# Every projection of a two-stage attention tower as three products of 16-bit parts, with rows, context and expert weights split on GpSimd and ScalarE

## The chip, the cores and the metric

The kernel runs on one core of one Trainium2 chip. The time is device microseconds of one execution, and the median of three runs is compared. PE is TensorE, ACT is ScalarE, DVE is VectorE, POOL is GpSimd, SP is SyncE, which issues most DMAs.

## What is computed

Token ids of 16 sequences of 512 become 256 wide rows, and two attention layers with residuals follow:

```python
h = emb[x] + pe                                        # 16 x 512 x 256
h = h + attn(layernorm(h))                             # stage 1, see below
h = h + moe(layernorm(h))                              # stage 2
# attn: q, v = x @ W.T + b with W = m / norm(V + B A) * (V + B A), k = x @ k_w.T + k_b,
#   16 heads of 16, attention along axis 0, out = ctx @ out_w.T + out_b
# moe: pooled = x.mean(axis=1); top 2 of 8 experts for each sequence from a small MLP
#   q, k, v, o = x @ Wm.T + sum_k gate_k * ((x @ V_k.T) * S_k) @ U_k.T + b
#   16 heads of 16 over the 512 tokens of a sequence
```

## The kernel before

Both stages are the same function, `attention(second)`, which handles 16 items of 512 tokens. In an item the 16 heads form four groups of four (g0 to g3). For a group PE makes scores (L513 or L515, token `s`), ACT their exponents (L684), PE once more the scores in the other order (L523 or L525, token `Ms`) of which DVE takes row maxima (L743 or L745) two groups ahead, and PE the context (L578 or L581, `pv`). Stage 2 has 16 such blocks a group, each of 512 columns. Stage 1 has 4 blocks a group, each of four 128-column matmuls.

Between the blocks stand tokens of other work: `t0`,`t1` turn the normalised rows (L619), `q0`..`k1` and `v0`,`v1` project them for the next item or the one after, `x` turns a group's context (L597; DVE then divides it, L768 and L772), `ct0`,`ct1` turn it back (L606), `o0`,`o1` project it (L645), `wo`,`wv`,`wq`,`wk` make a sequence's weights in stage 2 (POOL `coef`,`uc` L876 and L878, PE L656, DVE adds the main weights, L808), `pl` sums rows for the pooled mean (L665). In stage 1 the rows are also gathered (`pg`, POOL, L887), added to positions (`pa`, POOL, L903), and normalised (`pns` statistics L821, `nm` root on POOL, `pna` L838 for `xn`; `lns`,`lna` the same for the output rows `hnew`). `rb` adds a bias to the residual rows (POOL, L868), `vc` copies values (POOL, L862).

The order is written out by hand. `first_work` and `second_work` list the tokens of a group, `tokens` spreads them over its blocks, and every engine runs its own part of the same list, in order and from its own queue. An engine that waits at one token holds up all that stands behind it in the list. PE writes the projections into two PSUM banks, A and B, and the context turns into a third, T; a bank is free for the next token when its reader is done. Score and maximum tiles have two banks each, so PE is at most two blocks ahead of ACT and DVE.

All projection, turn and expert operands are float32 here, scores float16.

Of the kernel before, what the change touches and what calls it, by code (L numbers as in the profile page):

```python
# [22 lines left out]
P = 128  # L23
# [15 lines left out]

PARTS = dict(q=(0, 0, 1), k=(0, 1, 0))  # L40
# [20 lines left out]
class Phase:  # L61
# [30 lines left out]
    def first_work(self, n, g):  # L92

        items, late, roots = [], [], self.roots(n)
        if g == 0:
# [6 lines left out]
            if n >= 1:  # L102
                items += [("ct1", n - 1, 0), ("o0", n - 1, 0), ("o1", n - 1, 0)]
                late.append(("st", n - 1, 0))
        if g == 1:
            if have(n + 1):
                items += [("q1", n + 1, 0), ("k1", n + 1, 0)]
# [3 lines left out]
        if g == 2:  # L111
            if have(n + 1):
                items += [("sw", n + 1, 1), ("v0", n + 1, 0), ("v1", n + 1, 0)]
            items += [("pna", n + 2, 0)] if have(n + 2) else []
            late += [("rs", n, 0), ("rb", n, 0)]
        if g == 3:
            if have(n + 3):
                items.append(("pg", n + 3, 0))
                late.append(("pa", n + 3, 0))
            items.append(("ct0", n, 0))  # L120
            if n >= 1:
                items.append(("lna", n - 1, 0))
            if have(n + 2):
                items += [("t0", n + 2, 0), ("t1", n + 2, 0)]
# [3 lines left out]
            if have(n + 2):  # L128
                items += [(x, n + 2, 0) for x in ("q0", "k0")]
# [4 lines left out]
    def second_work(self, n, g):  # L134
# [9 lines left out]
        if g == 1:  # L144
# [12 lines left out]
        if g == 3:  # L157
            items.append(("ct0", n, 0))
            if have(n + 1):
                items += [("v0", n + 1, 0), ("v1", n + 1, 0)]  # L160
                late += [("vc", n + 1, i) for i in range(3)]
            if have(n + 2):
                items += [(x, n + 2, 0) for x in ("t0", "t1", "wq", "wk")]
        return items, late

    def tokens(self, n):

        if n == -1:
            prepare = lambda m: ([(x, m, 0) for x in ("prep", "pg", "pa", "ps", "pns")] + self.roots(m - 2)
                                 + [(x, m, 0) for x in ("pna", "t0", "t1")]  # L170
                                 + [(x, m, 0) for x in ("wq", "wk", "wv")[:3 - m] if self.second])
# [7 lines left out]
        if n == ITEMS:  # L179
            out = [("pv", n - 1, (3, self.steps - 1)), ("x", n - 1, 3), ("ct1", n - 1, 0), ("o0", n - 1, 0), ("o1", n - 1, 0)]  # L180
            if not self.second:
                out += [("lns", n - 1, 0)] + self.roots(n) + [("lna", n - 1, 0), ("pl", n - 1, 0)]
            return in_two(out) + [("st", n - 1, 0), ("s2", n - 1, 0)]
        out = []
        for g in range(GROUPS):
# [4 lines left out]
            turned = [("x", *before)] if have(before[0]) else []  # L190
# [50 lines left out]
def tower(nc, ctx, io, out):  # L241
# [8 lines left out]
    xn_dram = dram("xn_rows", [SEQ * BATCH, D], F32)  # L250
# [11 lines left out]
    hnT = sb("hnT", [P, KC, TOK], F32)  # L262
    ctxS = sb("ctxS", [P, TOK], F32)
    ctxn = sb("ctxn", [P, NT, D], F32)
    ctxT = sb("ctxT", [P, KC, TOK], F32)
    res = sb("res", [P, NT, D], F32)
    hout = sb("hout", [P, NT, D], F32)
    hnew = sb("hnew", [P, NT, D], F32)
    part = {(a, c, i): sb(f"part_{a}{c}{i}", [P, TOK], F16) for a in "qk" for c in range(2) for i in range(2)}
    W = {a: sb(f"w_{a}", [P, KC, D], F32) for a in "qkvo"}  # L270
# [898 lines left out]
```

## Time and profile before

| | |
|---|---|
| median of three runs | 1954.32 us (1951.69 to 1956.36) |
| the profiled execution | 1949.93 us, its span 1948.0 us |
| busy: PE, DVE, ACT, POOL | 1684.4, 1344.8, 1050.3, 380.4 us |
| stage 1, window 104 to 735 us | 631.0 us, PE busy 533.28 |
| stage 2, window 835 to 1912 us | 1077.0 us, PE busy 1047.16 |

Busy times are shares of one span of 1948.0 us. The two windows are the steady loops of the two stages; setup, the fill of each stage, and the gating between the stages are the rest.

### The profile page before, as it was taken

What the parts mean: (1) busy time and instruction counts of PE and PEld (TensorE: products, weight loads), DVE (VectorE), ACT (ScalarE), POOL (GpSimd) and SP (SyncE); (2) the same over time, 40 slices, a digit from 0 to 9 for tenths busy, and PEclk for the clock granted to TensorE, in tenths of its full rate; (3) what the DMA queues carried; (4) which work ended last, traced back from release to release, by engine and by line L of the source; (5) the groups of instructions that cost most, each with busy time, mean ns of one, the idle gap of its engine ahead of it and who ended that gap; (6) DMA issues with size and microseconds to landing.
All of it is one profiled execution on the core that took longest, in us unless ns stands there. A gap on an engine that the chain in (4) does not pass through costs nothing.

```text
span 1948.0 us, 38480 instructions
## 1 busy us (share of the span) xinstructions
PE 1684.4 (86%) x11671; PEld 761.4 (39%) x11671; DVE 1344.8 (69%) x2737; ACT 1050.3 (54%) x1692; POOL 380.4 (20%) x796
## 2 busy tenths in 40 slices
PE   1478888888888873689999999999999999999997
PEld 0245555555555542223333333333333333333332
DVE  3277776777766753577777777777777777777782
ACT  0144444444444441056666766667666666666675
POOL 3243233323333121101111101101111111110110
PEclk9779899898998996789999999999999999999999
DMA  4344545545554421212222222122112221222111
GB/s 116 103 154 150 168 148 158 157 143 162 158 150 151 131 93 41 86 44 64 65 70 68 73 71 66 58 79 73 60 62 73 68 70 58 67 73 78 54 45 33
DMA packets 173743, 182.27 MB, mean 94 GB/s; under 512 B 21184, under 2 KB 165480, under 8 KB 173680
## 3 DMA queue, kind: packets, MB, share of 16 engines
q1 hardware_dynamic: 169072, 172.02, 28.4%
q0 software_dynamic: 3072, 8.39, 1.6%
q10 hardware_dynamic: 1536, 1.05, 0.2%
q8 instruction: 36, 0.59, 0.1%
q14 instruction: 27, 0.22, 0.0%
HBM read 96.20 MB, written 83.89 MB: 92 GB/s over the span
## 4 chain that ended last, share of the span: by engine, by line
PE 42%; DVE 9%; issue 4%; ACT 3%; DMA 0%; DVEq 0%; SPq 0%; ACTq 0%
PE ctxp L578 10%; PE sc L513 9%; DVE mf L743 7%; PE bankB L630 3%; PE bankA L630 3%; PE mx L523 3%; PE bankB L645 3%; PE bankA L645 3%; ACT prob L684 2%; PE bankT L597 1%; PE bankB L656 1%; PE bankA L656 1%; ACT part_k L699 1%; DVE mrow L762 1%; PE bankA L619 1%
## 5 line engine op out<-in xcount | busy, mean ns | idle before, releaser
L684 ACT ACTIVATE prob<-sc,expscale_f 128x512 f32<-128x512 f32 x1024 | 669.5, 688 | 362.4 <-PE sc L513 337.6
L743 DVE TENSOR_REDUCE mf<-mx 128x1 f32<-128x512 f32 x1024 | 663.4, 681 | 113.4 <-PE mx L523 111.6
L523 PE MATMUL mx<-kstack,qstack 56*128 56x512 f16 x1024 | 378.0, 394 | 19.3 <-DVE mf L743 12.1
L513 PE MATMUL sc<-qstack,kstack 58*128 58x512 f16 x1024 | 367.3, 387 | 24.4 <-ACT prob L684 18.3
L684 ACT ACTIVATE prob<-sc,expscale_a 128x512 f32<-128x512 f32 x256 | 171.1, 687 | 231.3 <-PE sc L515 196.3
L578 PE MATMUL ctxp<-prob,vp 128*32 128x512 f32 x2048 | 276.1, 611 | 0.8 <-ACT prob L684 0.8
L513 PEld LDWEIGHTS sc<-qstack,kstack 58*128 58x128 f16 x1024 | 86.3, 93 | 350.4 <-ACT prob L684 211.1
L745 DVE TENSOR_REDUCE mf<-mx 128x4 f32<-128x512 f32 x256 | 170.4, 676 | 18.8 <-PE mx L525 18.2
L862 POOL COPY vp<-vs 128x64 f32<-128x64 f32 x512 | 93.1, 234 | 435.0 <-DVE vs L788 340.9
L868 POOL TENSOR_TENSOR res<-res,bias_fo 128x1024 f32<-128x1024 f32 x16 | 37.7, 2355 | 584.5 <-DMA res<-h_rows 584.5
L630 PE MATMUL bankA<-hnT,w_q 128*128 128x512 f32 x256 | 141.5, 648 | 2.5 <-ACT hnT L713 1.8
L630 PE MATMUL bankB<-hnT,w_k 128*128 128x512 f32 x256 | 132.2, 620 | 0.0
L597 PE MATMUL bankT<-ident,ctxS 128*128 128x128 f32 x512 | 86.7, 294 | 52.1 <-DVE mrow L762 38.8
L523 PEld LDWEIGHTS mx<-kstack,qstack 56*128 56x128 f16 x1024 | 86.7, 93 | 107.7 <-DVE mf L743 105.4
L515 PE MATMUL sc<-qstack,kstack 58*128 58x128 f16 x1024 | 105.5, 228 | 17.9 <-DVE mf L745 8.9
L525 PE MATMUL mx<-kstack,qstack 56*128 56x128 f16 x1024 | 106.3, 228 | 3.2 <-DVE mf L745 3.1
L515 PEld LDWEIGHTS sc<-qstack,kstack 58*128 58x128 f16 x1024 | 59.9, 98 | 95.8 <-issue 70.4
L597 PEld LDWEIGHTS bankT<-ident,ctxS 128*128 128x128 f32 x512 | 57.8, 147 | 97.7 <-DVE mrow L762 48.0
L692 ACT COPY ctxS<-ctxp 128x512 f32<-128x512 f32 x128 | 75.1, 587 | 30.4 <-PE ctxp L581 27.6
L645 PE MATMUL bankB<-w_o,ctxT 128*128 128x256 f32 x256 | 83.2, 468 | 6.4 <-ACT ctxT L713 5.7
L619 PE MATMUL bankA<-ident,xn 128*128 128x128 f32 x128 | 25.7, 336 | 64.4 <-DVE xn L838 48.6
L887 POOL DMA_INDIRECT emb_t<-in_emb,idx_t x64 | 63.6, 994 | 84.7 <-DMA idx_t<-in_tokens 46.4
(206 smaller groups left out, 2056.2 us busy)
## 6 DMA issues: line engine op xcount, KB each, us to landing
kstack<-k_stack SPq DMA_DIRECT2D x256, 96.0 KB, 2.3
qstack<-q_stack SPq DMA_DIRECT2D x256, 96.0 KB, 2.3
q_stack<-part_q SPq DMA_DIRECT2D x64, 256.0 KB, 2.2
k_stack<-part_k SPq DMA_DIRECT2D x64, 256.0 KB, 2.4
res<-h_rows SPq DMA_DIRECT2D x32, 512.0 KB, 3.8
pe_t<-in_c_pe SPq DMA_DIRECT2D x16, 512.0 KB, 4.2
h_rows<-emb_t SPq DMA_DIRECT2D x16, 512.0 KB, 2.7
q_stack<-part_q SPq DMA_DIRECT2D x64, 128.0 KB, 2.1
```

Source lines behind the costliest of these rows:

```text
L513: return mm(to[:], kstack[rows, g, jj, t * P:(t + 1) * P], qstack[rows, g, jj, :], start=True, stop=True)
L515: return mm(to[:, cols], kstack[rows, g, jj, cols], qstack[rows, g, jj, cols], start=True, stop=True)
L523: return mm(to[:], qstack[rows, g, jj, t * P:(t + 1) * P], kstack[rows, g, jj, :], start=True, stop=True)
L525: return mm(to[:, cols], qstack[rows, g, jj, cols], kstack[rows, g, jj, cols], start=True, stop=True)
L578: last = mm(ctxp[32 * j:32 * j + 32, :], vp[:, step, h, :], prob[:, at + j, :], start=(step == 0), stop=(step == ph.steps - 1))
L597: last = nc.tensor.transpose(bank["T"][:, i * P:(i + 1) * P], ctxS[:, i * P:(i + 1) * P], ident[:])
L630: last = mm(bank[ph.bank_of[kind]][:], W[a][:, kc, c * P:(c + 1) * P], hnT[:, kc, :], start=(kc == 0), stop=(kc == KC - 1))
L645: last = mm(bank[ph.bank_of[kind]][:, piece * D:(piece + 1) * D], src[:, kc, i * P:(i + 1) * P], W[a][:, kc, :], start=(kc == 0), stop=(kc ...
L684: nc.scalar.activation(prob[:, at, :], sc[k % 2][:], ACT.Exp, scale=expscale[fam][:, 0:1]).then_inc(s["exp_done"], 1)
L743: ins = nc.vector.tensor_reduce(mf[:, t, j:j + 1], mx[k % 2][:], AX.X, ALU.max, negate=True)
L745: ins = nc.vector.tensor_reduce(mf[:, :, j], mx[k % 2][:].rearrange("p (i q) -> p i q", i=NT), AX.X, ALU.max, negate=True)
L862: ins = nc.gpsimd.tensor_copy(vp[:, i, g * GH:(g + 1) * GH, 0:HD], vs[:, i, g * 64:(g + 1) * 64].rearrange("p (j e) -> p j e", j=GH))
```

## The change

Every operand of a projection is kept as two float16 parts, a high part and the rest, and a product is the sum of three float16 matmuls (high with high, high with low, low with high). This holds for q, k, v and o in both stages; the expert products stay float32, and the pooled mean is a sum of two products. Weights are scaled by powers of two so that the parts fit (`fit`), and scores and outputs are scaled back with `unfit`: DVE's output add becomes a multiply and add. The turns `t0`,`t1`,`ct0`,`ct1` move eight float16 blocks each, four of each part, in place of four float32 ones.

New work splits the operands. On POOL, `cs` splits each group's context (a cast and a subtraction of 128x256), four times an item in both stages, and `ws` splits each of the four weights of an item in stage 2 (128x512). In stage 1 `xs` and `hs` split the normalised rows: ACT casts 128x1024, POOL subtracts. In setup DVE scales and splits four weights (four more operations of 512 columns and one more scaling than before), and ACT squares two more tensors. In the gating ACT squares 15 tensors, not 8. The normalised rows go to DRAM as pairs of float16, with the same bytes.

The tokens move too. In stage 1 `q1` goes from g1 to g0, ahead of `ct1`; `pna` stands in g2 ahead of `v0` with `xs`; `lna` and `hs` stand at the start of g3, ahead of the gather `pg`; `pl` follows `q0` and `k0`. In stage 2 `wq`,`wk` move to the head of g3, their splits behind `ct0`, and `t0`,`t1` come last; `wso` stands between `wo` and `wv`.

```diff
+PRODUCTS = ((0, 0), (0, 1), (1, 0))
...
@@ first_work
             if n >= 1:
+                items += [("q1", n + 1, 0)] if have(n + 1) else []
                 items += [("ct1", n - 1, 0), ("o0", n - 1, 0), ("o1", n - 1, 0)]
...
         if g == 2:
             if have(n + 1):
                 items += [("sw", n + 1, 1), ("v0", n + 1, 0), ("v1", n + 1, 0)]
-            items += [("pna", n + 2, 0)] if have(n + 2) else []
+            if have(n + 2):
+                items = [("pna", n + 2, 0), ("xs", n + 2, 0)] + items
             late += [("rs", n, 0), ("rb", n, 0)]
         if g == 3:
+            if n >= 1:
+                items += [("lna", n - 1, 0), ("hs", n - 1, 0)]
             if have(n + 3):
                 items.append(("pg", n + 3, 0))
                 late.append(("pa", n + 3, 0))
             items.append(("ct0", n, 0))
-            if n >= 1:
-                items.append(("lna", n - 1, 0))
...
@@ second_work
-            items.append(("wo", n, 0))
+            items += [("wo", n, 0), ("wso", n, 0)]
             if have(n + 1) and n >= 0:
-                items.append(("wv", n + 1, 0))
+                items += [("wv", n + 1, 0), ("wsv", n + 1, 0)]
...
         if g == 3:
+            if have(n + 2):
+                items += [("wq", n + 2, 0), ("wk", n + 2, 0)]
             items.append(("ct0", n, 0))
+            if have(n + 2):
+                items += [("wsq", n + 2, 0), ("wsk", n + 2, 0)]
...
@@ tokens
-            turned = [("x", *before)] if have(before[0]) else []
+            turned = [("x", *before), ("cs", *before)] if have(before[0]) else []
...
@@ ACT
+                def high_rows(src, dst, made, done, freed):
...
+                        nc.scalar.copy(dst[:, :, 0:D], src[:]).then_inc(s[done], 1)
...
@@ POOL
+                def split_context(m, value, g):
...
+                    nc.gpsimd.tensor_copy(ctxh[:, :, cols], ctxn[:, :, cols]).then_inc(s["ctx_high"], 1)
+                    hold(pool, s["ctx_high"], value(lambda m: slot(m, g) + 1))
+                    nc.gpsimd.tensor_tensor(ctxh[:, :, low], ctxn[:, :, cols], ctxh[:, :, cols], ALU.subtract).then_inc(s["ctx_split"], 1)
+
+                def split_weights(a):
+                    def f(m, value, _):
+                        hold(pool, free[ph.bank_of["w" + a]], value(use("w" + a)))
+                        nc.gpsimd.tensor_copy(Wh[a][:, :, 0, :], W[a][:]).then_inc(s["w_high"], 1)
+                        hold(pool, s["w_high"], value(lambda m: split_count(m, a)))
+                        nc.gpsimd.tensor_tensor(Wh[a][:, :, 1, :], W[a][:], Wh[a][:, :, 0, :], ALU.subtract).then_inc(s["w_split"], 1)
+                    return f
+
+                def low_rows(src, dst, made, done):
+                    def f(m, value, _):
+                        hold(pool, s[made], value(lambda m: m + 1))
+                        nc.gpsimd.tensor_tensor(dst[:, :, D:2 * D], src[:], dst[:, :, 0:D], ALU.subtract).then_inc(s[done], 1)
+                    return f
```


**Order on POOL in stage 2.** Before, in one pass of the loop, POOL (`coef` and `uc` are the scaled expert factors, `res` the residual rows):

```order
L876 COPY coef_o<-coef 128x1
...
L878 TENSOR_SCALAR uc_o<-uall_o,coef_o 128x256 [waits f_coef_ready]
...
L876 ISA [waits f_bankA_ready]
L876 COPY coef_v<-coef 128x1
...
L878 TENSOR_SCALAR uc_v<-uall_v,coef_v 128x256 [waits f_coef_ready]
...
L868 TENSOR_TENSOR res<-res,bias_fo 128x1024 [waits f_d_res]
...
L876 COPY coef_q<-coef 128x1
...
L878 TENSOR_SCALAR uc_q<-uall_q,coef_q 128x256 [waits f_coef_ready]
L876 ISA [waits f_bankB_ready]
L876 COPY coef_k<-coef 128x1
...
L878 TENSOR_SCALAR uc_k<-uall_k,coef_k 128x256 [waits f_coef_ready]
```

Of the changed kernel, g1: the two rows of `wh_o` (the split of the o weights) stand between the factors of o and those of v, and the first of them waits for bank B, which DVE frees with the sum of the weights `w_o`.

```order
L918 COPY coef_o<-coef 128x1
...
L920 TENSOR_SCALAR uc_o<-uall_o,coef_o 128x256 [waits f_coef_ready]
...
L945 CAST wh_o<-w_o 128x2x256 [waits f_bankB_free]
L947 TENSOR_TENSOR wh_o<-w_o,wh_o 128x2x256 [waits f_w_high]
L918 ISA [waits f_bankA_ready]
L918 COPY coef_v<-coef 128x1
...
L920 TENSOR_SCALAR uc_v<-uall_v,coef_v 128x256 [waits f_coef_ready]
```

And in g3 of the changed kernel the split of group 2's context stands ahead of the factors of k, where nothing stood between the factors of q and of k before:

```order
L938 CAST ctxh<-ctxn 128x4x64 [waits f_bankT_free,f_bankA_ready]
L940 TENSOR_TENSOR ctxh<-ctxn,ctxh 128x4x64 [waits f_ctx_high]
...
L918 ISA [waits f_bankB_ready]
L918 COPY coef_k<-coef 128x1
...
L920 TENSOR_SCALAR uc_k<-uall_k,coef_k 128x256 [waits f_coef_ready]
```

**Order on PE in stage 2, g3.** Before, at the end of the group, the products of q and of k close the item, far behind the factors that POOL makes for them (`bankA`,`bankB` are the PSUM banks):

```order
L656 MATMUL bankA<-uc_q,vall_q 128x256 [waits f_uc_ready,f_bankA_free]
L513 MATMUL sc<-qstack,kstack 128x512 [waits f_exp_done]
L523 MATMUL mx<-kstack,qstack 128x512 [waits f_max_done]
L578 MATMUL ctxp<-prob,vp 32x512 [waits f_exp_done]
L578 MATMUL ctxp<-prob,vp 32x512 x3
L656 MATMUL bankA<-uc_q,vall_q 128x256
...
L656 MATMUL bankB<-uc_k,vall_k 128x256 [waits f_uc_ready,f_bankB_free]
...
L656 MATMUL bankB<-uc_k,vall_k 128x256
```

In the changed kernel they stand at the head of the group. The first product of k comes two blocks (two pairs of `sc` and `mx`) behind the turn of group 2's context, the split of which is ahead of k's factors on POOL.

```order
L614 MATMUL bankT<-ident,ctxS 128x128 [waits f_ctx_copied,f_bankT_free]
L614 MATMUL bankT<-ident,ctxS 128x128 x3
L530 MATMUL sc<-qstack,kstack 128x512 [waits f_exp_done]
L540 MATMUL mx<-kstack,qstack 128x512 [waits f_max_done]
L530 MATMUL sc<-qstack,kstack 128x512 [waits f_exp_done]
L540 MATMUL mx<-kstack,qstack 128x512 [waits f_max_done]
L682 MATMUL bankB<-uc_k,vall_k 128x256 [waits f_uc_ready,f_bankB_free]
```

**Order on POOL in stage 1, g2 to g3.** Before, the residual add, the gather, the addition of positions and the value copies follow one another (the first `res` row is of g2):

```order
L868 TENSOR_TENSOR res<-res,bias_ao 128x1024 [waits a_d_res]
...
L887 DMA emb_t<-in_emb,idx_t 128x256 [waits a_d_h0]
L887 DMA emb_t<-in_emb,idx_t 128x256 x3
...
L903 TENSOR_TENSOR emb_t<-emb_t,pe_t 128x1024 [waits a_d_x,a_d_pe]
...
L862 COPY vp<-vs 128x4x16 [waits a_pv_done]
L862 COPY vp<-vs 128x4x16 x3
```

Of the changed kernel in the same place: the split of group 2's context and the subtraction for the output rows, `hnewh`, stand between the residual add and the gather.

```order
L910 TENSOR_TENSOR res<-res,bias_ao 128x1024 [waits a_d_res]
...
L938 CAST ctxh<-ctxn 128x4x64 [waits a_bankA_ready]
...
L940 TENSOR_TENSOR ctxh<-ctxn,ctxh 128x4x64 [waits a_ctx_high]
L953 TENSOR_TENSOR hnewh<-hnew,hnewh 128x4x256 [waits a_hnew_high]
...
L929 DMA emb_t<-in_emb,idx_t 128x256 [waits a_d_h0]
L929 DMA emb_t<-in_emb,idx_t 128x256 x3
...
L969 TENSOR_TENSOR emb_t<-emb_t,pe_t 128x1024 [waits a_d_x,a_d_pe]
```

## Rows read from the trace of the kernel before

**Rows 1.** The page, part 1: busy time of each engine.
```profile
PE 1684.4 (86%) x11671; PEld 761.4 (39%) x11671; DVE 1344.8 (69%) x2737; ACT 1050.3 (54%) x1692; POOL 380.4 (20%) x796
```

**Rows 2.** Windows: start:end, length, then busy us of PE, PEld, DVE, ACT, POOL, clock.
```profile
104.00:735.00 631.00, 533.28 (x5640) 341.12 (x5635) 438.73 (x1042) 275.81 (x437) 198.89 (x360) 0.92 0.48 147
...
835.00:1912.00 1077.00, 1047.16 (x5656) 370.09 (x5652) 823.35 (x1480) 733.13 (x1174) 138.26 (x369) 0.99 0.21 66
```

**Rows 3.** Line 868 (POOL residual add): duration ns, first and last start.
```profile
L868 POOL TENSOR_TENSOR res<-res,bias_ao x16: 2357/2378/2539, 126.9 to 718.9; 128x1024 f32<-128x1024 f32 x16
L868 POOL TENSOR_TENSOR res<-res,bias_fo x16: 2347/2354/2365, 872.0 to 1912.8; 128x1024 f32<-128x1024 f32 x16
```

**Rows 4.** Timeline of PE, stage 2: start us, us, what; a projection piece, the next score.
```profile
1122.41 1.12 PE L630 MATMUL bankA<-hnT,w_q 128*128 128x512 f32 x2
1123.47 0.39 PE L513 MATMUL sc<-qstack,kstack 58*128 58x512 f16 x1
```

**Rows 5.** Timeline of PE, stage 2, group 1: experts of o, then of v.
```profile
1142.61 1.07 PE L578 MATMUL ctxp<-prob,vp 128*32 128x512 f32 x8
1143.61 0.70 PE L656 MATMUL bankB<-uc_o,vall_o 128*128 128x256 f32 x2
1144.24 0.39 PE L513 MATMUL sc<-qstack,kstack 58*128 58x512 f16 x1
...
1144.56 0.70 PE L656 MATMUL bankA<-uc_v,vall_v 128*128 128x256 f32 x2
```

**Rows 6.** Timeline of DVE there, and at the context of group 1.
```profile
1144.34 0.69 DVE L808 TENSOR_TENSOR w_o<-bankB,main_o 128x512 f32<-128x512 f32 x1 [0.91 <-PE bankB L656]
...
1154.28 0.42 DVE L772 TENSOR_TENSOR ctxn<-bankT,rden 128x256 f32<-128x256 f32 x1 [0.16 <-DVE rden L768]
```

**Rows 7.** Timeline of POOL, stage 2, group 0: the factors of v.
```profile
1115.75 0.19 POOL L876 COPY coef_v<-coef 128x1 f32 x1
1116.14 0.92 POOL L878 TENSOR_SCALAR uc_v<-uall_v,coef_v 128x256 f32<-128x256 f32 x1 [0.20 <-POOL coef_v L876]
```

**Rows 8.** Timeline of PE, stage 2: the context turn of group 1.
```profile
1153.16 0.66 PE L597 MATMUL bankT<-ident,ctxS 128*128 128x128 f32 x4
1153.74 0.39 PE L513 MATMUL sc<-qstack,kstack 58*128 58x512 f16 x1
```

**Rows 9.** Timeline of POOL, stage 1, from group 3 to the next item.
```profile
327.76 2.46 POOL L868 TENSOR_TENSOR res<-res,bias_ao 128x1024 f32<-128x1024 f32 x1 [9.34 <-DMA res<-h_rows]
331.67 1.11 POOL L887 DMA_INDIRECT emb_t<-in_emb,idx_t  x1 [1.45 <-DVE xn L838]
...
340.72 2.36 POOL L903 TENSOR_TENSOR emb_t<-emb_t,pe_t 128x1024 f32<-128x1024 f32 x1 [4.12 <-DMA emb_t<-in_emb,idx_t]
343.03 2.88 POOL L862 COPY vp<-vs 128x64 f32<-128x64 f32 x16
```

**Rows 10.** Timeline of DVE, stage 1: statistics of the gathered rows.
```profile
345.36 1.39 DVE L821 BATCH_NORM_STATS2 stats_pn<-emb_t 128x6 f32<-128x256 f32 x4
```

**Rows 11.** Timeline of PE, stage 1: context turns of group 3 and of the item.
```profile
331.68 0.66 PE L597 MATMUL bankT<-ident,ctxS 128*128 128x128 f32 x4 [3.06 <-DVE mrow L762]
...
345.50 0.66 PE L606 MATMUL bankA<-ident,ctxn 128*128 128x128 f32 x4 [1.02 <-DVE ctxn L772]
```

**Rows 12.** Line 838 (DVE, normalisation): duration ns min/median/max.
```profile
L838 DVE TENSOR_SCALAR xn<-emb_t,aggr,root x64: 398/404/2598, 44.9 to 656.4; 128x256 f32<-128x256 f32 x64
```

**Rows 13.** Timeline of PE, stage 1: output projection after an idle stretch.
```profile
306.98 3.30 PE L645 MATMUL bankB<-w_o,ctxT 128*128 128x256 f32 x8
310.12 1.89 PE L645 MATMUL bankA<-w_o,ctxT 128*128 128x256 f32 x8
```

**Rows 14.** Timeline of DVE, setup: one scaling of 512 columns.
```profile
27.07 0.48 DVE L430 TENSOR_SCALAR w_k<-w_k,fit_a 128x512 f32<-128x512 f32 x1
```

**Rows 15.** Timeline of ACT, gating: squares of 256 and of 512 columns.
```profile
751.78 0.42 ACT L1100 ACTIVATE spare<-uall_q 128x256 f32<-128x256 f32 x1
...
752.33 0.63 ACT L1100 ACTIVATE spare<-main_q 128x512 f32<-128x512 f32 x1
```

More of the change, by code:

```diff
@@ L106, in first_work @@
             if have(n + 1):
-                items += [("q1", n + 1, 0), ("k1", n + 1, 0)]
+                items += [(x, n + 1, 0) for x in (("k1",) if n >= 1 else ("q1", "k1"))]
             items = ([("lns", n - 1, 0)] if n >= 1 else []) + roots + items
@@ L628, in f @@
                             if c == 0:
-                                read_out(value, kind, "t0", "t1", *(["w" + a] if second else []))
-                        last = mm(bank[ph.bank_of[kind]][:], W[a][:, kc, c * P:(c + 1) * P], hnT[:, kc, :], start=(kc == 0), stop=(kc == KC - 1))
+                                read_out(value, kind, "t0", "t1")
+                                if second:
+                                    pe.wait_ge(s["w_split"], value(lambda m: split_count(m, a)))
+                        for i, (of_w, of_x) in enumerate(PRODUCTS):
+                            last = mm(bank[ph.bank_of[kind]][:], Wh[a][:, kc, of_w, c * P:(c + 1) * P], hnT[:, kc, of_x, :],
+                                      start=(kc == 0 and i == 0), stop=(kc == KC - 1 and i == 2))
                         if kc == KC - 1:
@@ L638, in f @@
                             before_use(pe, value, kind)
-                            if kind == "v0" and second:
-                                read_out(value, kind, "wv")
+                            if half == 0 and second:
+                                pe.wait_ge(s["w_split"], value(lambda m: split_count(m, a)))
                             if kind == "o0":
-                                read_out(value, kind, "ct0", "ct1", *(["wo"] if second else []))
+                                read_out(value, kind, "ct0", "ct1")
                         i = 2 * half + piece
                         for kc in range(KC):
-                            last = mm(bank[ph.bank_of[kind]][:, piece * D:(piece + 1) * D], src[:, kc, i * P:(i + 1) * P], W[a][:, kc, :],
-                                      start=(kc == 0), stop=(kc == KC - 1))
+                            for no, (of_w, of_x) in enumerate(PRODUCTS):
+                                last = mm(bank[ph.bank_of[kind]][:, piece * D:(piece + 1) * D], src[:, kc, of_x, i * P:(i + 1) * P],
+                                          Wh[a][:, kc, of_w, :], start=(kc == 0 and no == 0), stop=(kc == KC - 1 and no == 2))
                         if piece:
```

206 lines of the change are left out of this document (122 added, 84 removed).

## The prediction

> **What bounds the kernel now.** The first view is the page's list of busy times: PE is busy for 86% of the span, DVE for 69%, ACT for 54%, and POOL for only 20% [rows 1]. The second is the table of windows, because the two stages differ. In stage 2 PE works 1047.2 of 1077 us, so every microsecond that it waits is a microsecond of the total. In stage 1 it works 533.3 of 631 us at a mean clock of 0.92, and no engine is full: there the end is set by chains between engines [rows 2]. The third is the line of the residual add, which runs once an item and so gives the pitch: (718.9 - 126.9) / 15 = 39.5 us an item in stage 1, (1912.8 - 872.0) / 15 = 69.4 us in stage 2 [rows 3]. I then read timelines where the change puts new work ahead of something that PE waits for. POOL is the engine to watch: it is idle four fifths of the time, but its queue is in order, and a late arrival there stops PE.
>
> **What it saves.** A projection piece is two float32 matmuls and takes 1.12 us, a float16 matmul of as many columns 0.39 us [rows 4]. If the two stream four units and the one a single unit over a common fixed part, the unit is (1.12 - 0.39) / 3 = 0.24 us, and three float16 matmuls take one unit less than the float32 pair. An item has 16 such pieces (8 for q and k, 8 for v and o, counted in 512 columns), 3.9 us at most. The 256-column matmuls of v and o need one and a half times as many weight loads as now, so I take 3.3 us (2.5 to 3.9). The turns move as many bytes with twice the instructions, and I count them as equal. Nothing else gets shorter on PE.
>
> **What POOL's new work costs.** The trace has no cast and no float16 subtraction on POOL, so these are bounded by its other rows. An addition over 1024 columns takes 2.35 us [rows 3], in proportion 0.6 for 256 columns and 1.2 for 512, and somewhat more with the fixed part. A scaling of 256 takes 0.92 [rows 7]. For the cast, sixteen copies of 64 columns take 2.88 us, 0.18 each [rows 9], so 256 columns lie between 0.18 (all fixed cost) and 0.72 (none); I take 0.4, and 0.6 for 512. One POOL instruction that waits for the one before starts 0.20 us later [rows 7]. So a context split is 0.4 + 0.2 + 0.7 = 1.3 us (0.7 to 2.0), a weight split 0.6 + 0.2 + 1.25 = 2.05 (1.1 to 3.5), a subtraction of 1024 columns 2.35. The Trainium skill (GPSIMD Engine Reference, 4.1 Engine selection) advises VectorE for elementwise work, since two-input operations on GpSimd take about twice as long there; the 2.35 us against VectorE's 0.69 for 512 columns agree. By that page alone a cast would run at line rate, which is within the bounds above.
>
> **Stage 2, the first new wait (`wv`).** Before, the factors of v were made on POOL right behind those of o, some 28 us before PE asked for them (1116.14 against 1144.56) [rows 5, 7]. Now the split of the o weights stands between, and it waits for DVE's sum `w_o`, which needs PE's own products of o. So the chain starts where PE ends the second product of o, at 1144.24 [rows 5]: 0.1 to DVE, 0.69 for the sum [rows 6], 0.1 to POOL, 2.05 for the split, 0.19 + 0.2 + 0.92 for coefficient and factors [rows 7], 0.1 to PE, 4.35 us in all. In that time PE has two score blocks, 0.32 us each (1144.24 to 1144.56), and one context product, 1.00 us (1142.61 to 1143.61), 1.64 together [rows 5]. It waits **2.7 us** (1.8 to 4.2). Even with a split that costs nothing 0.65 would be left.
>
> **Stage 2, the second new wait (`wk`).** In g3 the split of group 2's context now stands ahead of the factors of k. Before, they came right behind those of q, far ahead of PE. The turn ends at about 1153.74 in the nearest case [rows 8], DVE's divided context at 1154.28 + 0.42 = 1154.70 [rows 6]; then 0.1, the split 1.3, the factors 1.3, and 0.1 to PE: 3.75 us after the turn. PE has two blocks, 0.64 us, to do until `wk`. It waits **3.1 us** (2.5 to 3.9), 1.8 with a free split. Behind both waits stand the next score blocks in PE's queue, and ACT and DVE, at most two blocks behind, run dry.
>
> A wait has a price after its end as well. After an idle stretch the same eight matmuls took 3.30 us, and 1.89 in the next call [rows 13], the two levels of the clock, 1.2 and 2.4 GHz. Stage 2 is at 0.99 now [rows 2]. Two stalls of some 3 us an item that each cost half of such a difference of 1.41 give 1.4 us; together with waits of DVE's small operations on POOL's (0.3) I take **1.7** (0 to 3.5). The sum of stage 2 is 2.7 + 3.1 + 1.7 - 3.3 = 4.2 an item; wk's chain may also meet the maxima in DVE's queue, one of 0.69, and I add 0.5: **+4.7 an item**, over 14.5 items **+68 us**.
>
> **Stage 1.** The chain is gather, positions, statistics. Before, from the residual add at 327.76 it went: gather issued from 331.67, positions added from 340.72 to 343.08, value copies to 345.91 [rows 9], statistics on DVE at 345.36 [rows 10], and PE's turn `ct1` at 345.50 [rows 11]. Now the subtraction for the output rows (2.35), with the ACT cast ahead of it and DVE's normalisation ahead of that, stands before the gather, which then starts 4 to 5 us later, and the statistics behind it hold up DVE's maxima. `ct1` also waits now for a context split, which stands behind the value copies (2.88) on POOL. That gives a `ct1` 5.5 to 7.5 us later than at 345.50, say 6.5. Against it stand the 3.3 us of savings on PE, some of which is idle time now: **+3.3 us an item** (0 to 6), over 14 items **+46**. The long normalisation of xn (its median is 404 ns, its longest 2598, beside the residual add [rows 12]), after which PE waited 3.06 us [rows 11], does not go: the one for the output rows takes its place beside the add.
>
> **Outside the loops**, +31 us: setup +4.2 (five more DVE operations of 512 columns, 0.48 for a scaling [rows 14] and some 0.7 for those with two inputs, and a bias); two split chains before the first scores, each ACT 1.05 (0.42 for 256 columns and 0.63 for 512 give 0.21 for each further 256 [rows 15]) and POOL 2.35 with 0.2 between, less 3.4 of faster projections, +4; the last rows of stage 1, +2.4; gating, seven more squares of 0.6, 4.2, and two more scalings, +5.4; the first weights of stage 2, +15, since for three weights of the first item and two of the second the split (2.05) and sum come one behind the other ahead of the projections.
>
> **The sum** is made against the profiled execution, 1949.93 us, 0.2% under the median of 1954.32: 1950 + 31 + 46 + 68 = **2095 us**, 7% slower.
>
> **The rivals.**
> A, as above, 2040 to 2150 us: chance 0.60.
> B, the other side: the two factors in stage 2 are there in time. That needs chains of 1.64 and 0.64 us in place of 4.35 and 3.75; it decides when both waits together fall under about 1.1 us an item (3.3 saved, less 31 / 14.5 = 2.1 for the fixed costs), with stage 1 unchanged. For it speaks that PE sometimes arrives late for other reasons; against it that DVE's sum alone leaves 0.65 and 1.8. With no wait at all the time is 1950 + 31 - 3.3 x 15 = 1930. Chance 0.09 for faster, 0.03 for a balance within 0.2%.
> C, only the two waits count: no clock price, and stage 1 takes its extra chain in PE's idle time of 98 us. 1950 + 31 + 14.5 x (5.8 - 3.3) = 2017, with 1990 to 2040 around it: chance 0.18.
> D, contention: xn's 2598 ns shows that a DVE operation waits out a POOL instruction of 2.4 us [rows 12]. If each of the four added splits of either kind (13.4 us of POOL an item in stage 2) held up DVE once for half its length, 1.7 x 4 = 6.7 us of DVE an item would come, of which some 3 reach PE: 2095 + 45 = 2140, and up to 2200 with stage 1's subtractions. Chance 0.10. The Trainium skill (SBUF — State Buffer, two separate sides) calls the port pair of VectorE and GpSimd an exclusive lock for a whole instruction, which agrees with the 2598 ns; the 0.69 us maxima read PSUM, so I hold most of DVE's work to be outside it.
>
> **Numbers.** The likeliest case gives 2095. Its own range is 2040 to 2150. To leave no more than 2 in 10 outside, the range goes from **1985** (C and the lower bounds of the splits) to **2160** (most of D). Differences up to about 0.2% can't be told from none. Slower 0.88, within it 0.03, faster 0.09.
>
> **What would show it.** Right: PE's expert products of v and k waiting on POOL's `uc_v` and `uc_k` for about 3 us each in every item; residual adds 74 us apart in stage 2 and about 43 in stage 1; PE's `ct1` in stage 1 waiting for the context split; a clock under 0.99 in stage 2; 15 squares in the gating. Wrong: factors of v and k made in time; splits under half a microsecond; a stage 1 pitch of 39.5 or less, which would mean that the later gather finds its cover in the shorter projections.

## The result and the profile after

The changed kernel takes 2152.81 us (median of 4 runs, 2149.5 to 2162.14), the kernel before 1953.01 us beside it: a ratio of 1.104, interval 1.0995 to 1.1082. The forecast was 2095 us, slower, with a range of 1985 to 2160.

The page of the changed kernel, part 1, answers to [rows 1]:

```profile
span 2153.3 us, 42299 instructions
...
PE 1632.0 (76%) x12951; PEld 715.8 (33%) x12951; DVE 1380.1 (64%) x2744; ACT 1142.5 (53%) x1745; POOL 692.4 (32%) x1212
```

PE has less to do (1632 for 1684 us), but waits for more of a longer span, and POOL works 312 us more. The line of the residual add in the changed kernel (L910) gives the pitch as in [rows 3], and the windows between its first and last starts the state of each loop:

```profile
L910 POOL TENSOR_TENSOR res<-res,bias_ao x16: 2343/2358/2405, 134.9 to 769.4; 128x1024 f32<-128x1024 f32 x16
L910 POOL TENSOR_TENSOR res<-res,bias_fo x16: 2341/2351/2356, 951.8 to 2115.0; 128x1024 f32<-128x1024 f32 x16
```

```profile
134.90:769.40 634.50, 445.92 (x5896) 287.49 (x5896) 423.38 (x997) 310.86 (x441) 307.35 (x498) 0.92 0.45 139
951.80:2115.00 1163.20, 1017.42 (x6080) 353.17 (x6080) 816.39 (x1426) 736.80 (x1140) 302.09 (x605) 0.89 0.19 59
```

Stage 1 has (769.4 - 134.9) / 15 = 42.30 us an item for 39.47, stage 2 (2115.0 - 951.8) / 15 = 77.55 for 69.39. The clock in stage 2 is 0.89, where it was 0.99 in the window before [rows 2]. The whole 205.3 us of the span can be put in order with these rows:

| part of the span | forecast | measured |
|---|---|---|
| up to the first residual add | +8.2 | +8.0 |
| stage 1, 15 items | +46 | +42.5 |
| last item of stage 1, gating, first weights | +22.8 | +29.3 |
| stage 2, 15 items | +68 | +122.4 |
| after the last residual add | 0 | +3.1 |

(The fixed parts of the forecast, 31 us, are spread here over the rows that hold them.) All but stage 2 came within 7 us. The two rows of the loops in the forecast are those of the text, for 14 and 14.5 items. The measured 2153 us lie inside the range, but 3 us above the 2040 to 2150 that the likeliest case had for itself.

In stage 2 the waits of PE from the first to the last residual add are, by line and releaser:

```profile
PE bankB L682 <- POOL uc_k L920: 43.9, 14, 3.2
PE sc L530 <- ACT prob L712: 43.4, 107, 0.8
PE bankA L682 <- POOL uc_v L920: 35.1, 14, 2.5
PE bankB L624 <- DVE w_k L851: 11.0, 14, 0.8
```

The two waits that were forecast stand there: 43.9 / 14 = 3.1 us each time for the factors of k (forecast 3.1) and 35.1 / 14 = 2.5 for those of v (2.7). Each comes 14 times in the 15 pitches of the loop, so together they are 79.0 / 15 = 5.3 us of the mean pitch. Two more were not forecast: PE waits 43.4 us for exponents, 11.5 before, and 11.0 for the sum of the k weights, which is new (the product of k and the turn `ct0` behind it both use bank B). The rows of the kernel before, from its first to its last residual add:

```profile
872.00:1912.80 1040.80, 1011.53 (x5484) 360.41 (x5476) 795.37 (x1430) 708.18 (x1135) 138.26 (x369) 1.00 0.21 66
```

```profile
PE sc L513 <- ACT prob L684: 11.5, 25, 0.6
```

The timeline of PE around the two products shows the waits one at a time:

```profile
1401.51 0.70 PE L682 MATMUL bankB<-uc_o,vall_o 128*128 128x256 f32 x2
...
1406.37 0.70 PE L682 MATMUL bankA<-uc_v,vall_v 128*128 128x256 f32 x2 [2.55 <-POOL uc_v L920]
...
1432.54 0.66 PE L614 MATMUL bankT<-ident,ctxS 128*128 128x128 f32 x4
...
1436.98 0.70 PE L682 MATMUL bankB<-uc_k,vall_k 128*128 128x256 f32 x2 [3.24 <-POOL uc_k L920]
```

The windows of 2 us behind the first of them show the clock (the number before the DMA share):

```profile
1404.00:1406.00 2.00, 0.00 (x0) 0.00 (x0) 0.13 (x1) 0.00 (x0) 1.79 (x3) 1.00 0.00 1
1406.00:1408.00 2.00, 1.63 (x6) 0.69 (x6) 0.54 (x1) 0.57 (x1) 0.32 (x1) 0.95 0.00 0
1408.00:1410.00 2.00, 1.67 (x7) 0.47 (x6) 1.80 (x5) 1.38 (x3) 0.82 (x2) 0.50 0.10 31
...
1416.00:1418.00 2.00, 2.00 (x10) 0.44 (x7) 0.59 (x1) 0.97 (x3) 0.00 (x0) 0.50 0.01 2
1418.00:1420.00 2.00, 2.00 (x16) 0.69 (x14) 1.76 (x5) 1.70 (x4) 0.21 (x1) 0.99 0.00 0
```

PE does nothing from 1404 to 1406 at a granted clock of 1.00, resumes at 1406.37, and from about 1408 to 1418 it is granted 0.50, which is 1.2 GHz. Behind the second wait the windows from 1439 to 1445 are at 0.50 as well. Some 17 us of each item of 77.55 run at the lower level.

POOL's new operations, by form:

```profile
L940 POOL TENSOR_TENSOR ctxh<-ctxn,ctxh 128x256 f16<-128x256 f32 x128 | 85.8, 670 | 19.2 <-POOL ctxh L938 16.0
...
L938 POOL CAST ctxh<-ctxn 128x256 f16<-128x256 f32 x128 | 50.9, 398 | 677.1 <-DVE ctxn L813 677.0
...
L953 POOL TENSOR_TENSOR hnewh<-hnew,hnewh 128x1024 f16<-128x1024 f32 x16 | 34.0, 2123 | 2.6 <-ACT hnewh L750 2.6
...
L947 POOL TENSOR_TENSOR wh_o<-w_o,wh_o 128x512 f16<-128x512 f32 x16 | 18.4, 1153 | 2.5 <-POOL wh_o L945 2.0
...
L945 POOL CAST wh_o<-w_o 128x512 f16<-128x512 f32 x16 | 9.8, 609 | 97.8 <-DVE w_o L851 97.8
```

The values taken were 0.4 and 0.6 us for the casts (0.40 and 0.61 measured), 0.7 and 1.25 for the subtractions (0.67 and 1.15), 2.35 for that of 1024 columns (2.12).

### The profile page after: what moved, and what is told of

Same layout as the page of the kernel before. It is cut to its first block, busy times and chain, and to the rows that moved or that the text cites. A ratio compares the mean times of both kernels' runs of the same rounds, so it can differ in the third digit from the quotient of the medians.

```text
span 2153.3 us, 42299 instructions
## 1 busy us (share of the span) xinstructions
PE 1632.0 (76%) x12951; PEld 715.8 (33%) x12951; DVE 1380.1 (64%) x2744; ACT 1142.5 (53%) x1745; POOL 692.4 (32%) x1212
## 4 chain that ended last, share of the span: by engine, by line
PE 37%; DVE 7%; ACT 6%; issue 6%; POOL 3%; ACTq 2%; DMA 0%; SPq 0%; DVEq 0%; POOLq 0%
PE ctxp L595 11%; PE sc L530 9%; ACT prob L712 4%; DVE mf L784 4%; PE bankA L671 3%; PE bankA L654 2%; PE bankB L671 2%; PE bankB L654 2%; PE mx L540 2%; ACTq L734 2%; PE bankB L682 1%; PE bankA L682 1%; PE bankT L614 1%; ACT part_k L727 1%; PE bankB L624 1%
## 5 line engine op out<-in xcount | busy, mean ns | idle before, releaser
L712 ACT ACTIVATE prob<-sc,unfit_f 128x512 f32<-128x512 f32 x1024 | 669.4, 690 | 426.0 <-PE sc L530 409.3
L530 PE MATMUL sc<-qstack,kstack 58*128 58x512 f16 x1024 | 399.7, 425 | 58.6 <-ACT prob L712 48.9
L540 PE MATMUL mx<-kstack,qstack 56*128 56x512 f16 x1024 | 405.3, 427 | 9.9 <-DVE mf L784 6.5
L595 PE MATMUL ctxp<-prob,vp 128*32 128x512 f32 x2048 | 313.7, 688 | 1.4 <-ACT prob L712 1.4
L712 ACT ACTIVATE prob<-sc,unfit_a 128x512 f32<-128x512 f32 x256 | 172.3, 688 | 221.9 <-PE sc L532 198.4
L938 POOL CAST ctxh<-ctxn 128x256 f16<-128x256 f32 x128 | 50.9, 398 | 677.1 <-DVE ctxn L813 677.0
L654 PE MATMUL bankA<-hnT,wh_q 128*128 128x512 f16 x384 | 113.8, 426 | 15.4 <-ACT hnT L741 14.5
L654 PE MATMUL bankB<-hnT,wh_k 128*128 128x512 f16 x384 | 108.9, 411 | 0.3 <-DVE part_k L820 0.3
L940 POOL TENSOR_TENSOR ctxh<-ctxn,ctxh 128x256 f16<-128x256 f32 x128 | 85.8, 670 | 19.2 <-POOL ctxh L938 16.0
L809 DVE RECIPROCAL rden<-bankT 128x16 f32<-128x16 f32 x128 | 31.4, 245 | 75.3 <-PE bankT L614 75.2
```

Source lines behind the costliest of these rows:

```text
L530: return mm(to[:], kstack[rows, g, jj, t * P:(t + 1) * P], qstack[rows, g, jj, :], start=True, stop=True)
L540: return mm(to[:], qstack[rows, g, jj, t * P:(t + 1) * P], kstack[rows, g, jj, :], start=True, stop=True)
L595: last = mm(ctxp[32 * j:32 * j + 32, :], vp[:, step, h, :], prob[:, at + j, :], start=(step == 0), stop=(step == ph.steps - 1))
L654: last = mm(bank[ph.bank_of[kind]][:], Wh[a][:, kc, of_w, c * P:(c + 1) * P], hnT[:, kc, of_x, :], start=(kc == 0 and i == 0), stop=(kc == ...
L712: nc.scalar.activation(prob[:, at, :], sc[k % 2][:], ACT.Exp, scale=unfit[fam][:, 0:1]).then_inc(s["exp_done"], 1)
```

## The experiments

**Factors first.** In stage 2 POOL makes the factors of v right behind those of o, and those of k right behind those of q. Separate tokens for POOL (`uq` to `uo`) let the rest of the order stand:

```diff
+            if self.second and kind == "wo":
+                out.append(("uo", m, x))
+                if True and ("wv", m + 1, 0) in listed:
+                    out.append(("uv", m + 1, x))
...
+            if self.second and kind == "wq":
+                out.append(("uq", m, x))
+                if True and n >= 0:
+                    out.append(("uk", m, x))
...
-                    h |= {"w" + a: scale_factor(a) for a in "qkvo"}
+                    h |= {"u" + a: scale_factor(a) for a in "qkvo"}
```

> The changed kernel with one difference on GpSimd in stage 2: the factors of v are made right behind those of o, ahead of the split of the o weights, and the factors of k right behind those of q, ahead of the context split of group 2. Theory (the two waits on the factors, 2.6 and 3.2 us an item, and the half clock that follows each of them, make up the loss in stage 2): both waits go, the granted clock in the loop returns to about 0.99, the pitch of an item falls from 77.6 to 65 to 67 us, and the time is 1970 to 1990 us. Rival 1 (the clock is low because of the shorter float16 products or of the added splits, not of the waits): the waits go, the clock stays near 0.87, the pitch is about 71.7 us, the time about 2065 us. Rival 2 (the next wait, on the split weights of v or on the split context, takes their place): 2100 us or more.

Measured: 2029.48 us, 1.0415 of the kernel before (1.0354 to 1.0475). Its window of the loop in stage 2, and PE's waits in it:

```profile
961.50:1991.50 1030.00, 959.02 (x6082) 341.73 (x6080) 809.57 (x1426) 734.14 (x1140) 302.21 (x605) 0.99 0.22 67
```

```profile
PE sc L549 <- ACT prob L731: 37.3, 91, 0.8
PE bankB L643 <- DVE w_k L870: 11.0, 14, 0.8
```

Both waits are gone and the clock is back at 0.99, so rival 1 falls: neither the float16 products nor the splits hold the clock down, the waits did. The pitch is (1991.5 - 961.5) / 15 = 68.67 us. That is 8.9 less than in the changed kernel, of which the waits themselves are 5.3; the other 3.6 us an item were the price of the half clock. PE's own time says the same: for as many matmuls it is busy 959.0 us where it was 1017.4, 3.9 us less an item.

But the pitch did not reach 65 to 67, nor the time 1970 to 1990. Against the kernel before, PE is busy 959 of 1030 us, not 1011 of 1041: the loop has 3.5 us less work for PE an item, and 2.8 us more idle time, 1.7 of it in the row of waits for exponents and 0.7 in that for the k weights.

**Only the factors of k first.** The same with the `uv` tokens left at `wv`.

> The changed kernel with only the factors of k made early; those of v stay behind the split of the o weights. Theory (each wait brings its own stretch of half clock): the wait of 3.2 us goes and with it the half clock behind it, 4.5 to 5.5 us an item together, 2070 to 2085 us. Rival (one wait is enough for the low clock): 3.2 us an item, about 2105 us.

Measured: 2084.21 us, pitch in stage 2 72.47 us, 5.1 less than the changed kernel. The wait for k is gone, that for v stays as it was:

```profile
PE bankA L701 <- POOL uc_v L939: 35.2, 14, 2.6
```

Of the 5.1 us the wait for k was 43.9 / 15 = 2.9, so it brought some 2.2 us of half clock with it. The remaining 3.8 us of the first experiment belong to the wait for v, 35.2 / 15 = 2.3, and 1.5 of half clock behind it. Each wait has its own price.

**The split of one weight in the kernel before.** Float32 products throughout; on POOL the split of the o weights, its result unused, stands behind `wo`:

```diff
+            if self.second and kind == "wo":
+                out.append(("wso", m, x))
```

> The kernel before, all products in float32, with one addition: the split of the o weights (cast and subtraction of 512 columns, its result unused) on GpSimd between the factors of o and those of v in stage 2. Theory (the order alone makes the wait, and the wait makes the half clock): TensorE waits 2.5 to 2.8 us an item at the first product of v, the clock falls to one half for several us behind it, and the time rises by 6 to 7 us an item, to 2045 to 2060 us. Rival (a wait costs its own length only, and the low clock belongs to the float16 products): 2.6 us an item, about 1992 us.

Measured: 2034.89 us, 1.0444 (1.0384 to 1.0505), 86 us more than the 1948.49 of the kernel before beside it. PE's waits in its loop, the window of the loop, and three windows of the clock:

```profile
PE bankA L665 <- POOL uc_v L887: 53.2, 14, 3.8
```

```profile
867.40:1989.90 1122.50, 1035.13 (x5485) 364.72 (x5477) 798.88 (x1430) 709.04 (x1135) 165.26 (x399) 0.96 0.20 61
```

```profile
1387.00:1388.00 1.00, 0.00 (x0) 0.00 (x0) 0.00 (x0) 0.00 (x0) 0.81 (x2) 0.79 0.00 0
...
1390.00:1391.00 1.00, 1.00 (x4) 0.28 (x3) 0.00 (x0) 0.00 (x0) 0.00 (x0) 0.50 0.00 0
...
1394.00:1395.00 1.00, 1.00 (x12) 0.31 (x4) 0.57 (x1) 0.51 (x1) 0.00 (x0) 0.80 0.55 132
```

The wait is 53.2 / 14 = 3.8 us, not 2.6: in this order PE has no context product between the two products and comes 1.0 us earlier. The pitch rises from 69.39 to 74.83, 5.4 us, of which the wait is 53.2 / 15 = 3.5. So 1.9 us an item came on top. Of these 1.6 are longer busy time of PE, 1035.1 us for 1011.5, from the half clock, which lasts from the window of 1387 to that of 1394. That is less than the theory had: the time lies under its 2045 to 2060 us. The rival, about 1992, falls: one misplaced split slows a kernel without any float16 projection by 4.4%.

**Another order in stage 1.** Gather first in group 3, the cast and split of the output rows behind the turns, and k1 in place of q1 ahead of `ct1`:

```diff
-                items += [("q1", n + 1, 0)] if have(n + 1) else []
+                items += [("k1", n + 1, 0)] if have(n + 1) else []
...
-                items += [(x, n + 1, 0) for x in (("k1",) if n >= 1 else ("q1", "k1"))]
+                items += [(x, n + 1, 0) for x in (("q1",) if n >= 1 else ("k1", "q1"))]
...
-            if n >= 1:
-                items += [("lna", n - 1, 0), ("hs", n - 1, 0)]
             if have(n + 3):
                 items.append(("pg", n + 3, 0))
                 late.append(("pa", n + 3, 0))
+            if n >= 1:
+                items.append(("lna", n - 1, 0))
             items.append(("ct0", n, 0))
             if have(n + 2):
-                items += [(x, n + 2, 0) for x in ("t0", "t1", "q0", "k0")]
+                items += [(x, n + 2, 0) for x in ("t0", "t1")]
+            if n >= 1:
+                items.append(("hs", n - 1, 0))
+            if have(n + 2):
+                items += [(x, n + 2, 0) for x in ("q0", "k0")]
...
```

> The changed kernel with another order in stage 1 alone: the gather stands first in group 3, ahead of the context split; the cast and split of the output rows come behind the turns of the next rows; and k1 (bank B) in place of q1 (bank A) stands ahead of the context turn ct1 (bank A). Theory (stage 1 is slower by 2.8 us an item through the order of the added work: ScalarE's cast ahead of the copies that free bank B, the gather behind the split, bank A held by q1): the pitch falls from 42.3 to 39.5 to 40.5 us and the time to 2110 to 2130 us. Rival (the added casts and subtractions themselves fill ScalarE and GpSimd): no difference beyond 10 us, 2143 to 2160 us.

Measured: 2103.23 us, some 7 us better than the theory had. The residual add in stage 1 of this kernel:

```profile
L914 POOL TENSOR_TENSOR res<-res,bias_ao x16: 2346/2358/2403, 134.9 to 711.6; 128x1024 f32<-128x1024 f32 x16
```

The pitch is (711.6 - 134.9) / 15 = 38.45 us, one less than in the kernel before. All that stage 1 lost was a matter of order. The gain of 1 us over the kernel before may be that of the shorter products, or of the order; the kernel before was not run with this order. With the part of group 3 alone (q1 left ahead of `ct1`):

> The changed kernel with only the group 3 part of the other order in stage 1: gather first, cast and split of the output rows behind the turns; q1 stays ahead of ct1. Theory (most of the loss in stage 1 is ScalarE's cast ahead of the copies that free bank B, 25 us of TensorE's waits): two thirds of the 50 us, 2115 to 2125 us. Rival (the loss is bank A held by q1 ahead of ct1): 2135 us or more.

Measured: 2136.79 us, pitch (739.5 - 135.2) / 15 = 40.29. By the pitch, group 3 gave 2.0 us an item and the exchange of q1 and k1 1.8, so the two weigh about the same; the time alone lies within the rival's 2135 us or more. The waits of PE at `ct1` for bank A agree, first in the changed kernel, then with the group 3 part alone:

```profile
PE bankA L624 <- POOL ctxh L940: 18.0, 6, 4.7
PE bankA L624 <- DVE part_q L820: 16.9, 9, 2.1
```

```profile
PE bankA L628 <- DVE part_q L824: 26.9, 14, 2.0
```

With group 3 put right `ct1` waits for the reader of q1 every time, and with k1 in its place that row is gone. Whether the cast or the gather was the cause within group 3 was not separated.

**Both orders together.**

> The orders of both stages changed together, factors first in stage 2 and the other order in stage 1. If the two losses are separate, the time is that of the changed kernel less the two gains: 1930 to 1965 us, about that of the kernel before. If they share a cause, more.

Measured: 1964.84 us, 1.008 (1.0048 to 1.0112). The gains measured one at a time, 123.3 and 49.6 us, would give 1979.9 from the 2152.81 of the changed kernel. Neither takes from the other: the two losses are separate. Where the 15 us beyond the sum come from was not looked into.

**First splits behind the first products.** Ahead of stage 2's loop the three products of an item come first, then the three splits:

```diff
-                                 + [(x + a, m, 0) for a in "qkv"[:3 - m] for x in ("w", "ws") if self.second])
+                                 + [(x + a, m, 0) for x in ("w", "ws") for a in "qkv"[:3 - m] if self.second])
```

> Both orders and, ahead of the loop of stage 2, the three expert products of an item first and their splits behind them, nothing else. Theory (the first weights cost 15 us because product, sum and split of each stand one behind the other): 6 to 10 us less than the kernel with both orders, 1952 to 1960 us. Rival (the splits still end last): no difference that can be told, 1960 to 1970 us.

Measured: 1952.0 us, 1.0001 (0.9973 to 1.003). In the changed kernel PE's first products had waited one after the other for POOL, which was splitting the weight before:

```profile
843.05 2.04 PE L682 MATMUL bankB<-uc_k,vall_k 128*128 128x256 f32 x4 [3.95 <-POOL uc_k L920]
849.04 2.05 PE L682 MATMUL bankA<-uc_v,vall_v 128*128 128x256 f32 x4 [3.94 <-POOL uc_v L920]
851.87 2.74 PE L654 MATMUL bankA<-hnT,wh_q 128*128 128x512 f16 x6 [0.79 <-DVE w_v L851]
```

From the first sum of q weights to the first projection were 3.08 us before the change (779.65 to 782.73), 12.73 in the changed kernel (839.14 to 851.87), and are 3.74 here. With this the three edits of order have taken back the whole loss.

**Work spread over the groups.** Both orders, first splits, and `v0`,`v1` in group 2; `t0` and the split of the q weights, `wsq`, move ahead of `ct0`:

```diff
-                items += [("q1", n + 1, 0), ("k1", n + 1, 0)]
+                items += [(x, n + 1, 0) for x in ("q1", "k1", "v0", "v1")]
...
+            if have(n + 2):
+                items += [("t0", n + 2, 0), ("wsq", n + 2, 0)]
             items.append(("ct0", n, 0))
             if have(n + 2):
-                items += [("wsq", n + 2, 0), ("wsk", n + 2, 0)]
+                items += [("wsk", n + 2, 0), ("t1", n + 2, 0)]
             if have(n + 1):
-                items += [("v0", n + 1, 0), ("v1", n + 1, 0)]
                 late += [("vc", n + 1, i) for i in range(3)]
-            if have(n + 2):
-                items += [("t0", n + 2, 0), ("t1", n + 2, 0)]
```

> The orders of both stages as in the kernel with both orders, with two more edits in stage 2: ahead of the loop the three expert products of an item come first and their splits behind them; and in the loop v0 and v1 move from group 3 to group 2, so that the groups hold 4, 9, 8 and 7 pieces of other work rather than 4, 9, 4 and 11, with t0 between the product of k and ct0. Theory (with the waits gone, what the shorter products save in crowded groups is lost again in sparse ones, where TensorE waits for the exponents, 37 us in the loop, and 11 more for the sum of the k weights ahead of ct0): the waits for exponents fall below 20 us, the pitch from 68.7 to 66 to 67 us, the time to 1920 to 1945 us, under the kernel before. Rival (ScalarE's own work bounds the loop): the pitch stays within 0.5 us of 68.7, 1950 us or more.

Measured: 1963.62 us, pitch in stage 2 69.77, slower than without this edit (68.81). Group 3 became 2.4 us shorter (20.02 to 17.67, medians from one turn of maxima on PE to the next) and group 2 3.4 us longer (14.65 to 18.06). The wait for the k weights went, but the waits for exponents stay at 37.5 us, where the theory wanted under 20. So the theory falls in this form: spreading the pieces evenly does not take these waits away. The rival had the pitch within 0.5 us of 68.7, which it is not. Why group 2 takes more was not found.

**Squares early.** The kernel with both orders and first splits, and ScalarE's 15 squares moved to the drain of stage 1:

```diff
-                out += [("lns", n - 1, 0)] + self.roots(n) + [("lna", n - 1, 0), ("hs", n - 1, 0), ("pl", n - 1, 0)]
+                out += [("sq", n - 1, 0), ("lns", n - 1, 0)] + self.roots(n) + [("lna", n - 1, 0), ("hs", n - 1, 0), ("pl", n - 1, 0)]
```

> The kernel with both orders and the first splits behind the first products, and one more edit: ScalarE's 15 squares of the expert weights, which need nothing of stage 1, run in the drain of stage 1, where ScalarE was idle for 11 us, and not in the gating. Theory (the gating is 24 us because all of its squares stand ahead of the scaling on one chain): 7 to 9 us less, 1942 to 1946 us. Rival (the pooled mean, not the scales, ends last there): 1949 to 1953 us.

Measured: 1937.03 us, **0.9947** of the kernel before (0.9926 to 0.9968); run once more on another occasion:

> The float16 version with both orders, first splits behind the first products and early squares, once more, on the same chip as the one above: 7 to 12 us under the kernel before.

1933.83 us, **0.9906** (0.9873 to 0.9939). This version beats both kernels, the kernel before by 0.5 and 0.9%. The kernel before with its own squares moved tells what the squares are worth alone:

> The kernel before, float32 products throughout, with its 8 squares of the expert weights in the drain of stage 1. It tells what of the faster version's gain is the float16 parts and what the squares. If the squares alone make it: 4 to 6 us under the kernel before and within 5 us of the float16 version with early squares. If the float16 parts with the other order add something of their own: at least 6 us slower than that version.

Measured: 1949.8 us, 0.9985 (0.996 to 1.001), no difference that can be told. So the gain is not that of the squares alone; the float16 parts together with their new order are worth the rest, under 1%. The two are not told apart: the kernel before was not run with the new order of stage 1, where the float16 version is 1 us an item ahead.

**v0 ahead of ct0.** The float16 version with early squares and one more edit in stage 2's group 3:

```diff
+            if have(n + 1):
+                items.append(("v0", n + 1, 0))
             items.append(("ct0", n, 0))
...
-                items += [("v0", n + 1, 0), ("v1", n + 1, 0)]
+                items.append(("v1", n + 1, 0))
```

> The same, and in stage 2 v0 (bank A) stands between the product of k and the context turn ct0 (both bank B), where TensorE waits 0.8 us an item for VectorE's sum of the k weights. Theory: that wait goes and 8 to 11 us with it, 1932 to 1938 us, faster than the kernel before by 0.6 to 1%. Rival (the bank's next wait, v1 behind the copy of ct0, or the exponents take it back): no difference from the kernel with the squares alone.

Measured: 1938.3 us, 0.9961 (0.9932 to 0.9989), as without it. PE's waits from 900 to 1880 us, first with the squares alone, then with v0 ahead of `ct0`:

```profile
PE sc L569 <- ACT prob L751: 33.9, 84, 0.8
PE bankB L663 <- DVE w_k L891: 10.2, 13, 0.8
```

```profile
PE sc L571 <- ACT prob L753: 43.1, 94, 0.9
```

The wait for the k weights went (10.2 us) and nearly all of it came back in the row of exponents (33.9 to 43.1). The rival holds.

## Why the prediction was right, and where it was off

**The two waits of stage 2** were forecast by chains from PE's own products over DVE and POOL back to PE. They came at 2.5 and 3.1 us (forecast 2.7 and 3.1), each named by the engine and factor that the text said. Taking the order away took the waits away; putting one split into the kernel before made one.

**The price after a wait** was a term taken too low: 1.4 us an item for two waits from one pair of rows [rows 13]. It measured 3.6 by the first experiment, 1.9 for a single wait in the kernel before, 2.2 for the wait for k alone. The mechanism was right, the size less than half. The rows of stage 1 showed one product at the lower level; the windows of stage 2 show that several blocks in a row run at it.

**The savings** were the other term, and the step that failed is that the 3.3 us saved on PE were taken off the pitch one for one. A projection piece went from 1.06 us to the next score [rows 4] to 0.75 in the changed kernel:

```profile
1461.15 0.82 PE L654 MATMUL bankA<-hnT,wh_q 128*128 128x512 f16 x3
1461.90 0.39 PE L530 MATMUL sc<-qstack,kstack 58*128 58x512 f16 x1
```

That is 0.31 x 16 = 5.0 us an item, more than the upper bound of 3.9; all of PE's busy time fell by 3.5 in the loop of the first experiment, about what was forecast. But without the two waits the pitch is only 0.6 to 0.7 us under that of the kernel before: of the 3.5 us, 2.8 came back as idle time. The step took PE's time for the loop's, because PE was at 97%. It did not ask how near the next limit was: with two score tiles PE can be no more than two blocks ahead of ScalarE, and where little other work lies between two blocks it waits for the exponents. Those waits rose from 11.5 us in the loop before to 37.3 with the factors first, and when the wait for the k weights was removed they took nearly all of its 10 us. That last pair shows that they can take back what is saved elsewhere. That ScalarE's pace is the whole of the limit is not shown: the loop has it busy only 71% of the time, spreading the work did not help, and no run had a third score tile.

So stage 2 came to -0.7 + 5.3 + 3.6 = 8.2 us an item, against -3.3 + 5.8 + 1.7 + 0.5 = 4.7 in the text: both errors had one sign. That the time still lies in the range is in part luck. Its upper end, 2160, was set for contention, rival D, and not for a dearer clock or a lost saving.

**Rival C** counted the two waits alone. It is excluded by the clock of 0.89 and by the 42.5 us that stage 1 did lose. **Rival B** needed the factors in time; they are not, unless moved, and even then stage 2 gains 0.7 us an item, not 3.3.

**Contention** (D) is there, but small: the first experiment keeps every split and has a shorter pitch in stage 2 than the kernel before. The text had the long normalisation pass from xn to the output rows. Most of it went instead. Before, xn took 848 ns in the mean and hnew 412; in the changed kernel they take 397 and 523:

```profile
L880 DVE TENSOR_SCALAR xn<-emb_t,aggr,root x64: 392/396/415, 47.3 to 689.2; 128x256 f32<-128x256 f32 x64
L880 DVE TENSOR_SCALAR hnew<-hout,aggr,root x64: 398/402/2441, 173.1 to 796.1; 128x256 f32<-128x256 f32 x64
```

The 2441 ns stand only in the last item. DVE's two small steps on the row maxima, `mh`, pay in its place: in stage 1 the first of them takes some 1.7 us once an item, beside the subtraction for `xh`, and in stage 2 the second takes 1.2 us in place of 0.18, beside that for the v weights:

```profile
1409.80 1.18 DVE L795 SCALAR_TENSOR_TENSOR mh<-mf,mh 128x16 f16<-128x16 f32 x1 [0.17 <-DVE mh L794]
```

```profile
1409.79 1.16 POOL L947 TENSOR_TENSOR wh_v<-w_v,wh_v 128x512 f16<-128x512 f32 x1 [0.19 <-POOL wh_v L945]
```

The waits of PE for `mh` in stage 2 of the changed kernel are 0.6 us in all. The Trainium skill (SBUF — State Buffer, two separate sides) calls the port pair of VectorE and GpSimd an exclusive lock for the whole instruction; the 2441 ns beside an addition of 2358 and the 1.18 us beside 1.16 agree with it.

**Stage 1** came at +2.8 us for 3.3, but by a path that the text had only in part. The gather did start 8.1 us behind the residual add (438.14 and 430.01 in one item), where it was some 4.2 before, so 3.9 later (forecast 4 to 5), and `ct1` did wait for the context split, but in 6 items only. Nearly half of the loss was bank A: q1 ahead of `ct1` holds it until ScalarE and DVE have read it out. The chain in the text leaves q1's move out.

**Outside the loops** the first weights cost what was said: 9.65 us more up to the first projection and 5.0 up to the first maximum, 15 forecast. So did the gating, with 24.05 us from the first square to the coefficients for 18.90 (5.4 forecast). From the last residual add of stage 1 to the first square it took 3.6 us more (2.4 forecast for the last rows). Not forecast were 5.5 us in the first item of stage 2 (42.76 from the first score to the first residual add, for 37.29), 2.6 of them its wait for the factors of v.

## What to carry to other kernels

When work is added to an engine with idle time, read its queue, not its busy share: what counts is which operation now stands behind a wait on the bottleneck engine's own result. Price a stall of TensorE at more than its length, here at half to three quarters as much again for the clock behind it, and take that from windows of the kernel itself. And before a saving on the busiest engine is put into the sum, ask which wait ends next: here 3.5 us an item of TensorE's time became 0.7.

## What the runs showed of the hardware

The clock's fall can come after the engine has resumed: in the windows above PE stands still from 1404 to 1406 at 1.00 and is granted 0.50 from about 1408 on, though it is busy then, for some 10 us. In the kernel before with one split the wait shown was 1.3 us longer (3.85 for 2.55); there the fall came within it (0.79 from 1387 to 1388, PE idle) and lasted some 7 us. So a longer wait was not followed by the longer stretch.

The casts on POOL take 398 ns for 256 columns and 610 for 512, 0.21 us for the second 256. That is the step of ScalarE's squares too [rows 15], which agrees with the Trainium skill (GPSIMD Engine Reference, 4.1 Engine selection), by which operations with one input run at about line rate there.
